# Input statistics of a graph layer: one batch of 28 blocks, or seven pieces between the maxima

### What does this kernel compute?

```
def layernorm_relu(x):                          # over the 128 features
    m, v = mean(x, -1), var(x, -1)
    return max((x - m) / sqrt(v + 1e-5), 0)

# x: (4096, 128) f32;  adj: (4096, 4096) int32, an entry is 1 with chance 1/256
h = layernorm_relu(x)
x = x + where(adj[i].any(), max over j with adj[i, j] != 0 of h[j], 0)   # layer 1
h = layernorm_relu(x)
x = x + elu(graph_attention(h, adj, W, a))      # layer 2, 4 heads of 32
```

### What was edited?

The eight codes of unit 0 go to eight banks of PSUM instead of one, and TensorE waits for no copy between them; ScalarE's casts and copies of unit 0 are interleaved in another order. The input comes in four transfers instead of two. The statistics of blocks 4 to 31 are taken in seven pieces of four blocks, one after the maximum of each step (t, s) named in `STATS_AT`; ScalarE takes the square root of each piece at the end of the same step of its own loop, and GpSimd waits for each piece. Two lesser moves: the casts of unit 2 go into the second half of unit 0, one each step, and the picks of unit 0's first half come ahead of its rest.

```diff
@@ -142,7 +142,7 @@
             over_pick_ready, over_gathered, over_maxed = sem("over_pick_ready"), sem("over_gathered"), sem("over_maxed")
             bit_set, want_set, slot_free, stat = sem("bit_set"), sem("want_set"), sem("slot_free"), sem("stat")
             pe_passed, vec_passed = sem("pe_passed"), sem("vec_passed")
-            x_in, x_rest_in = sem("x_in"), sem("x_rest_in")
+            x_in, x_next_in, x_mid_in, x_rest_in = sem("x_in"), sem("x_next_in"), sem("x_mid_in"), sem("x_rest_in")
             norm, norm_chain, const_built, ident_built, rank_built = (
                 sem("norm"), sem("norm_chain"), sem("const_built"), sem("ident_built"), sem("rank_built"))
             acc_zero, var_ready, sqrt_done, rstd_ready = (sem("acc_zero"), sem("var_ready"), sem("sqrt_done"),
@@ -151,6 +151,12 @@
             near_ps = [psum[:, 2 * i * GW:2 * (i + 1) * GW] for i in range(2)]
             rest_ps = psum[:, 4 * GW:6 * GW]
             code_ps, rest_code_ps = banks[6], banks[7]
+            early_code_ps = [banks[c] for c in (0, 1, 2, 3, 4, 5, 7, 6)]
+
+            def code_bank(u, c):
+                return early_code_ps[c] if u == 0 else code_ps
+
+            STATS_AT = {(0, 1): 1, (1, 0): 2, (1, 4): 3, (2, 2): 4, (3, 2): 5, (4, 2): 6, (5, 2): 7}
             MORE = 2 ** HB8
 
             def group(u):
@@ -202,12 +208,14 @@
                     sp.dma_start(xs[:, 0:WIN, :], x_view[:, 0:WIN, :]).then_inc(x_in, 16)
                     for q in range(WIN):
                         load(0, q)
-                    sp.dma_start(xs[:, WIN:NC, :], x_view[:, WIN:NC, :]).then_inc(x_rest_in, 16)
+                    sp.dma_start(xs[:, WIN:2 * WIN, :], x_view[:, WIN:2 * WIN, :]).then_inc(x_next_in, 16)
                     for q in range(WIN):
                         load(1, q)
+                    sp.dma_start(xs[:, 2 * WIN:4 * WIN, :], x_view[:, 2 * WIN:4 * WIN, :]).then_inc(x_mid_in, 16)
                     store(0)
                     for q in range(WIN):
                         load(2, q)
+                    sp.dma_start(xs[:, 4 * WIN:NC, :], x_view[:, 4 * WIN:NC, :]).then_inc(x_rest_in, 16)
                     store(1)
                     sp.dma_start(w_ext[:, 0:F], w_dram).then_inc(w_in, 16)
                     sp.wait_ge(a_zero, 1)
@@ -247,7 +255,7 @@
                             act.wait_ge(pick_ready, 4 * (u - 1) + 2 * half + 2)
                             act.wait_ge(rest_ready, 2 * (u - 1) + half + 1)
                         act.wait_ge(coded, 8 * u + c + 1)
-                        nc.scalar.copy(code[half][:, q, s * GW:(s + 1) * GW], code_ps).then_inc(code_ready, 1)
+                        nc.scalar.copy(code[half][:, q, s * GW:(s + 1) * GW], code_bank(u, c)).then_inc(code_ready, 1)
 
                     def rest_code_out(u, k):
                         if not 0 <= u < NU:
@@ -262,12 +270,16 @@
                         nc.scalar.activation(rstd[:, blocks], rstd[:, blocks], ACT.Sqrt).then_inc(sqrt_done, 1)
 
                     sqrt(0, slice(0, WIN))
-                    for half in range(2):
-                        cast(0, 2 * half)
-                        cast(0, 2 * half + 1)
-                        for c in range(4 * half, 4 * half + 4):
-                            code_out(0, c)
-                    sqrt(1, slice(WIN, NC))
+                    cast(0, 0)
+                    cast(0, 1)
+                    code_out(0, 0)
+                    code_out(0, 1)
+                    cast(0, 2)
+                    code_out(0, 2)
+                    code_out(0, 3)
+                    cast(0, 3)
+                    for c in range(4, 8):
+                        code_out(0, c)
                     for q in range(WIN):
                         cast(1, q)
                     for t in range(NU + 1):
@@ -283,8 +295,13 @@
                                 rest_code_out(t - 1, s + 6)
                             if j == 1:
                                 code_out(t + 1, 4 * half + 2)
-                            if j % 2 == 1:
+                            if t == 0 and s >= 4:
+                                cast(2, s - 4)
+                            elif t > 0 and j % 2 == 1:
                                 cast(t + 2, 2 * half + j // 2)
+                            if (t, s) in STATS_AT:
+                                w = STATS_AT[t, s]
+                                sqrt(w, slice(WIN * w, WIN * (w + 1)))
 
                 @block.tensor
                 def _(pe):
@@ -298,12 +315,12 @@
                             return
                         q, s = c // 2, c % 2
                         pe.wait_ge(mask_ready, WIN * u + q + 1)
-                        if 8 * u + c > 0:
+                        if u > 0:
                             pe.wait_ge(code_ready, 8 * u + c)
                         if u > LATE and c % 4 == 0:
                             taken = pe.snap(n_over)
                             hold(pe, over_maxed, taken + 1, pe_passed)
-                        nc.tensor.matmul(code_ps, rank_w[:], mask_t[u % 2][:, q, s * GW:(s + 1) * GW],
+                        nc.tensor.matmul(code_bank(u, c), rank_w[:], mask_t[u % 2][:, q, s * GW:(s + 1) * GW],
                                          start=True, stop=True).then_inc(coded, 1)
 
                     def near(u, s):
@@ -334,6 +351,8 @@
                         pe.wait_ge(rest_ready, 2 * u + q // 2 + 1)
                         if 8 * u + k > 0:
                             pe.wait_ge(rest_code_ready, 8 * u + k)
+                        else:
+                            pe.wait_ge(code_ready, 8)
                         if q > 0:
                             nc.tensor.matmul(rest_code_ps, count_rest[:], part(q - 1), start=False, stop=False,
                                              skip_group_check=True)
@@ -439,9 +458,9 @@
                     nc.gpsimd.memset(a_diag[:], 0.0).then_inc(a_zero, 1)
                     nc.gpsimd.affine_select(out=ident[:], in_=ident[:], compare_op=ALU.not_equal, fill=1.0,
                                             base=0, pattern=[[-1, P]], channel_multiplier=1).then_inc(ident_built, 1)
-                    pool.wait_ge(rstd_ready, 1)
                     link = linker(pool, norm)
                     for w in range(1, NWIN):
+                        pool.wait_ge(rstd_ready, w)
                         r = slice(WIN * w, WIN * (w + 1))
                         link(nc.gpsimd.tensor_tensor(hc[:], xs[:, r, :], mv[:, r, 0:1].to_broadcast([P, WIN, F]), ALU.subtract))
                         link(nc.gpsimd.tensor_tensor(hc[:], hc[:], rstd[:, r].unsqueeze(2).to_broadcast([P, WIN, F]), ALU.mult))
@@ -617,14 +636,11 @@
                     link(nc.vector.tensor_copy(hparts[:, 0:WIN, 0, :], h[:]))
                     link(nc.vector.tensor_tensor(hparts[:, 0:WIN, 1, :], h[:], hparts[:, 0:WIN, 0, :], ALU.subtract))
                     vec.sem_inc(h_ready, 1)
-                    rest_of(0, 0)
                     picks(0, 0, 0)
                     picks(0, 0, 1)
+                    rest_of(0, 0)
                     for g in range(2 * HB8):
                         nc.vector.memset(bit[:, g // HB8, g % HB8:g % HB8 + 1], float(2 ** g)).then_inc(bit_set, 1)
-                    vec.wait_ge(x_rest_in, 16)
-                    statistics(vec, link, range(WIN, NC), var_ready, sqrt_done, 2)
-                    vec.sem_inc(rstd_ready, 1)
                     vec.wait_ge(acc_zero, 1)
                     vec.wait_ge(bit_set, 2 * HB8)
 
@@ -660,6 +676,16 @@
                                 rest_picks(t - 1, half)
                                 more_leftovers(t - LATE, half, near_done)
                             statistic(t, s)
+                            if (t, s) in STATS_AT:
+                                w = STATS_AT[t, s]
+                                if w == 1:
+                                    vec.wait_ge(x_next_in, 16)
+                                elif w < 4:
+                                    vec.wait_ge(x_mid_in, 16)
+                                else:
+                                    vec.wait_ge(x_rest_in, 16)
+                                statistics(vec, link, range(WIN * w, WIN * (w + 1)), var_ready, sqrt_done, w + 1)
+                                vec.sem_inc(rstd_ready, 1)
 
 
         second = ExitStack()
```

### What does the profiler show before the change?

One profiled execution on the slowest core, in us unless ns is written; L12 is line 12 of the kernel. 1 busy time (PEld: TensorE's weight loads), 2 busy tenths in 40 slices (PEclk: granted clock), 3 DMA queues, 4 the chain that ended last, 5 costly groups with the idle time before them and its releaser, 6 DMA issues. The chain is left out here.

```text
span 1236.7 us, 25046 instructions
## 1 busy us (share of the span) xinstructions
PE 1128.5 (91%) x9291; PEld 730.8 (59%) x9291; DVE 1122.6 (91%) x1533; ACT 850.5 (69%) x1102; POOL 66.0 (5%) x59
## 2 busy tenths in 40 slices
PE   3999999999999999999999565599999999999994
PEld 0344444443444443444444163599999999999994
DVE  6899999998999998899999377999999999999995
ACT  4766666564666664566653045799999999999992
POOL 3940000000000000000000004000000000000000
PEclk9999999999999999999999877699999999999997
DMA  8654554443554543445420006103321340232000
GB/s 272 224 185 138 171 171 141 167 139 119 186 167 144 171 142 115 156 144 178 138 87 1 2 1 287 56 2 104 138 104 52 138 171 19 104 137 104 19 2 19
DMA packets 39174, 148.91 MB, mean 120 GB/s; under 512 B 8820, under 2 KB 13556, under 8 KB 32884
## 3 DMA queue, kind: packets, MB, share of 16 engines
q1 hardware_dynamic: 39032, 147.02, 34.6%
HBM read 111.22 MB, written 35.72 MB: 119 GB/s over the span
## 5 line engine op out<-in xcount | busy, mean ns | idle before, releaser
L1131 PE MATMUL psum<-vals,hmat 128*128 128x165 f16 x4096 | 423.4, 237 | 30.5 <-DVE hmat L1208 23.8
L1131 PEld LDWEIGHTS psum<-vals,hmat 128*128 128x128 f16 x4096 | 315.5, 97 | 36.5 <-issue 30.6
L562 DVE TENSOR_TENSOR acc<-psum,acc 128x1024 f32<-128x1024 f32 x256 | 312.9, 1222 | 23.1 <-PE psum L321 12.5
L321 PE MATMUL psum<-pick,hparts 128*128 128x512 f16 x1024 | 268.8, 386 | 0.1
L352 PE MATMUL psum<-rest_pick,hparts 128*128 128x512 f16 x1024 | 251.3, 379 | 4.6 <-DVE acc L571 4.6
L250 ACT CAST code<-psum 128x512 f16<-128x512 f32 x256 | 150.3, 587 | 145.1 <-PE psum L306 144.9
L258 ACT CAST rest_code<-psum 128x512 f16<-128x512 f32 x256 | 151.5, 592 | 125.2 <-PE psum L340 125.2
L1134 PE MATMUL psum<-acc,mask 128*128 128x132 f16 x1024 | 210.2, 220 | 0.0
L1134 PE MATMUL psum<-plus,mask 128*128 128x132 f16 x1024 | 209.1, 220 | 0.0
L321 PEld LDWEIGHTS psum<-pick,hparts 128*128 128x128 f16 x1024 | 100.8, 99 | 125.9 <-issue 11.9
L352 PEld LDWEIGHTS psum<-rest_pick,hparts 128*128 128x128 f16 x1024 | 99.6, 98 | 120.9 <-issue 6.7
(11 more groups left out here) (148 smaller groups left out, 1012.1 us busy)
## 6 DMA issues: line engine op xcount, KB each, us to landing
adjs<-in_adj_t SPq DMA_DIRECT2D x128, 512.0 KB, 3.9
mask_t_dram<-mask_t SPq DMA_DIRECT2D x32, 1024.0 KB, 6.8
mask<-mask_t_dram SPq DMA_DIRECT2D x16, 2048.0 KB, 8.3
srow<-s_dram SPq DMA_DIRECT2D x4, 1024.0 KB, 5.6
wh<-s_dram SPq DMA_DIRECT2D x4, 1024.0 KB, 10.6
out_x<-acc SPq DMA_DIRECT2D x4, 512.0 KB, 3.3
last_row<-rest_code SPq DMA_DIRECT2D x64, 1.0 KB, 2.4
xs<-in_x SPq DMA_DIRECT2D x1, 256.0 KB, 3.0
```

Source lines behind the costliest of these rows:

```text
L321: last = nc.tensor.matmul(near_ps[s % 2][:, side * GW:(side + 1) * GW], hparts[:, WIN * window(u) + q, k, :], pick[half][r][:, q % 2, side ...
L562: nc.vector.tensor_tensor(acc_of(u), near_ps[s % 2], acc_of(u), ALU.max).then_inc(maxed, 1)
L1131: nc.tensor.matmul(banks[b][:, k * CH:(k + 1) * CH], m[:, k, b * P:(b + 1) * P], vals[:, c, 2 * a + k, :], start=(c == 0 and k == 0), stop ...
```

### What were the times without the change?

| | |
|---|---|
| time, median of 3 runs | 1235.91 us (1235.09 to 1237.94) |
| profiled execution: its time / its span | 1238.25 us / 1236.7 us |
| busy: TensorE / VectorE / ScalarE / GpSimd | 1128.5 / 1122.6 / 850.5 / 66.0 us |
| `near_max`, one (L562, 128x1024) | 1222 ns, 256 of them |
| code copy, one (L250, 128x512) | 587 ns, 256 of them |
| mask cast, one (L240, 128x1024) | 1048 ns, 128 of them |
| gather matmul, one (L321) | 386 ns, 1024 of them |

### What did the forecast say?

From about 45 us VectorE and TensorE were taken to bound the kernel together. Terms -9.1 + 4.8 + 8.4 gave +4.1 us; with unit 0 perhaps winning 1 to 2 us more, it settled at +2.3 us, 1238.2 us (1231.5 to 1243.5).

### What happened to the run time?

The kernel now needs 0.8% more time.

The changed kernel takes 1246.39 us, median of 4 runs (1243.58 to 1246.84), against 1235.94 us for the kernel before, median of 4: a ratio of 1.008, 95% interval 1.0067 to 1.0093. It is slower by 10 us. The profiled execution has a span of 1245.0 us (its time 1246.62 us) against 1236.7 us.

A forecast was written before the change was run, and what follows sets the result against it.

The forecast's parts named there:

- what unit 0 wins at the start: Start of the kernel: ScalarE starts unit 1's casts at about 15.8 us, not 24.87, so unit 0 ends about 9.1 us earlier.
- two pieces in unit 1: Unit 1, where VectorE sets the pace: 5.6 us less some 0.8 us of idle time, 4.8 us lost.
- four pieces in units 2 to 5: Units 2 to 5, one piece each: 2.1 us lost per piece, 8.4 us in all.
- the casts of unit 2 that leave its first half: Unit 0: with these casts gone from its first half, it may win another 1 to 2 us.
- 0.7 us hidden by TensorE's lead: Units 2 to 5: TensorE's lead of part of a step hides perhaps 0.7 us of each piece.
- The rival for the other side: Units 2 to 5: buffers hide most, 0.5 us lost per piece; -3.8 us, 1232.1 us; chance of over 0.2% faster 0.22.

### Why was the prediction wrong?

The main cause, shown by a run: the pieces of statistics put VectorE's time into a loop in which VectorE and TensorE are both full. With the arithmetic of six pieces left out, and everything else of the change in place, the kernel took 1228.1 us instead of 1246.4 us, and TensorE's waits in that stretch fell from 16.7 to 3.1 us. With one batch behind the first maximum instead of the seven pieces it took 1233.3 us. The prediction named this mechanism, but forecast 1238.2 us (1231.5 to 1243.5), within 0.2% of before. It added up three terms: what unit 0 wins at the start, what two pieces in unit 1 cost, and what four pieces in units 2 to 5 cost. Each was too kind.

- **Unit 0, forecast to end 9.1 us earlier, and another 1.8 us for the casts of unit 2 that leave its first half: 7.7 us.** The first maximum came 10.7 us earlier, but unit 0's last only 7.7 us. The sum let ScalarE run back to back into unit 1; its casts did start 10.4 us earlier, but the last of them waited 2.19 us for its transfer and ended only 8.1 us earlier. The moved casts gave nothing that shows: from its third maximum to its last, unit 0 took 10.7 us, and 10.4 us before. Against the 10.9 us in the sum, 3.2 us are missing.
- **Two pieces in unit 1, forecast at 4.8 us: 7.8 us.** The pieces themselves were sized well, 2.80 us each where 2.8 us was forecast. What was left out of the sum is what a piece releases: GpSimd starts to normalize at its end and slows VectorE's comparisons that follow (a collision, below). In unit 1 the rest comparison took 1.49 for 0.68 us, the picks 1.69 for 1.28 us, the rest picks 1.74 for 1.21 us, twice each: 3.5 us. With GpSimd's normalization of six windows left out of both kernels, unit 1 lost 4.3 us.
- **Four pieces in units 2 to 5, each with 0.7 us hidden by TensorE's lead, forecast at 8.4 us: 10.3 us.** Measured by VectorE's steps, the kernel went from +0.1 to +10.4 us over these units. The four pieces took 2.83, 2.82, 3.36 and 3.34 us up to the next maximum, 12.4 us; the last two are no longer in arithmetic, but VectorE then idled 0.5 us more before the maximum. With GpSimd's windows left out of both kernels the loss here was 9.2 us, so about 0.8 us of each piece was hidden, near the 0.7 us, which the prediction had worked out from no row; the other 1.1 us are collisions.

The three errors, 3.2, 3.0 and 1.9 us, are nearly all of the 8.2 us between 1238.2 and 1246.4 us. The step that failed is the sum's treatment of the early gain as certain and of a piece as nothing but its own arithmetic. The pieces alone were forecast at 13.2 us (4.8 + 8.4) and cost 13.5 us (4.3 + 9.2); the early gain fell 3.2 us short, 2.2 us of it the wait for a transfer that the sum did not have, and the collisions, which the sum had at nothing, added 4.6 us to the 13.5. The rival for the other side, that buffers hide all but 0.5 us of each of the last four pieces, is refuted: these lost 9.2 us even without collisions.

How much the collisions weigh in the times: with GpSimd's normalization of six windows left out the changed kernel took 1239.2 us, 6 to 7 us less, and the kernel before, treated alike, 1235.1 us, 1.7 us less than its own time. So about 5 us of the loss come from the windows that the pieces moved onto the full stretch. That agrees with the 4.6 us of the traces. These shares don't add up with the 18 us that went with the arithmetic of the pieces: there the comparisons were still stretched, by 6.8 us, and yet the stretch from the last maximum of unit 0 to the first rest maximum in unit 6 took only 2.5 us more than before (99.1 against 96.6 us). That one delay hides part of another is likely and not shown. The Trainium skill says in "GPSIMD Engine Reference", section "8. Key points", that GpSimd shares its SBUF interfaces with VectorE and contends with VectorE instructions in a 2-port mode or with two SBUF inputs. The trace agrees that the two contend: the rest picks, which read and write SBUF alone, took 2.00 for 1.21 us, and the maxima, with one input from PSUM, were not slowed (1.21 to 1.23 us). Whether the picks ran in a 2-port mode no run here shows.

The meetings with ScalarE's square root were not the cause: without them the changed kernel took 1244.0 us, 1.5 us less by the ratios, and the two intervals overlap.

What remains of the change's good part is the early start. The small form of the statistics also costs more in total: one batch of 28 blocks took 9.1 us of VectorE, from 16.99 to 26.07 us, and six pieces of four blocks took 18 us from their first instruction to the next maximum (2.80 + 2.80 + 2.83 + 2.82 + 3.36 + 3.34), since the chain around the root takes 1.28 us for 4 columns (39.61 to 40.89 us) and 1.55 us for 28. The Trainium skill, in "VectorE: DVE Perf Modes", section "Rules for kernel authors", advises for chained operations to keep down the number of operations. The traces agree: the reciprocal takes 0.18 us for 4 columns and 0.33 us for 28, the step before the last 0.16 and 0.19 us.

### What carries over to other kernels?

Work that stands in the way at the start may still be in the cheapest place: before moving it into a loop, look whether the engine that does it has idle time there, and if TensorE and that engine are both full, count it at little less than its duration (here 2.1 to 2.3 us lost for each piece of 2.8 to 3.4 us, without the collisions). Cutting a chain of short dependent instructions into pieces multiplies it (about 1.3 us each here), so here one large batch where an engine waits anyway beat small ones where it doesn't. And follow what a moved step releases: here GpSimd's windows came along, from a stretch with more room into one with less.

### What did the runs show of the hardware?

Beside a GpSimd memset, cast or operation on two tensors, a VectorE comparison or scalar operation on SBUF seems to wait until that instruction is over, not to run at a lower rate: in the changed kernel a rest comparison of 0.68 us ended 0.55 us behind GpSimd's operation (43.74 and 43.19 us), a rest pick of 1.21 us 1.08 us behind it (73.80 and 72.72 us). The clearest case is the memset that one experiment put at the start, in the timeline of the changed kernel without GpSimd's windows:

```profile
6.48 5.22 POOL L462 MEMSET hparts<- 128x6144 f16 x1
...
7.46 0.69 DVE L635 TENSOR_TENSOR h<-xs,mv 128x512 f32<-128x512 f32 x1
8.19 0.69 DVE L637 TENSOR_TENSOR h<-h,rstd 128x512 f32<-128x512 f32 x1
8.92 3.06 DVE L639 TENSOR_SCALAR h<-h 128x512 f32<-128x512 f32 x1
```

The scalar operation takes 0.43 us elsewhere; here it lasts until 11.98 us, 0.28 us behind the memset's end at 11.70 us. The two tensor operations ahead of it, each with two inputs from SBUF, ran beside the same memset at their usual 0.69 us. So two SBUF inputs alone did not make VectorE wait here, beside a memset, which reads nothing; whether they would beside a GpSimd instruction that reads, no run here shows. Beside GpSimd's own scalar operation the wait is not the rule: in the changed kernel one lasted from 43.28 to 45.94 us, a pick that began inside it at 44.79 us kept its 0.68 us, and the next, begun at 45.39 us, took 1.09 us and ended 0.54 us behind it.
